# Dequantised weights moved from GpSimd to VectorE, residual sums placed behind the norm, and a new order of steps in a twelve-block decoder

## The edit

- GpSimd no longer dequantises `wt`. VectorE does it in three parts of 256 columns, as `(q - 7.5) * scale`, behind stream 0's gatherings of experts 4, 5 and 6 of the first mixture. The factor 1/7.5 is applied where the low-rank product is added, in the same two instructions as before. The counts waited for go from 4 to 5.
- GpSimd's `xs = x + bias` waits until VectorE has written the block's `xn`.
- In the attention blocks without a window, ScalarE's four copies of the turned probabilities (L598) stand in another order: before, `exp0 exp1 copy0 exp2 copy1 exp3 copy2 copy3`; after, `exp0 exp1 copy0 exp2 exp3 copy1 copy2 copy3`.
- `TURNS` and `HUMS` are new throughout. The number of matmuls of zeros that `HUMS` turns on is 110 before (65 and 45) and 110 after (63 and 47).

```diff
@@ TURNS: how many steps of each stream an engine takes in turn (lists for PE, ACT, DVE, POOL)
-TURNS = [[0, 4, 2, 1, 2, 1, 3, 4, 2, 6, 1, 1, 1, 1, 3, 4, 2, 4, 1, 1, 4, 3, 1, 1, 2, 5, 5, 1, 3, 2, 2, 9, 13, 1, 1, 5, 1,
...
+TURNS = [[0, 8, 8, 2, 1, 6, 1, 6, 6, 4, 1, 2, 1, 6, 1, 1, 3, 1, 7, 3, 4, 6, 3, 3, 10, 1, 2, 7, 1, 3, 1, 1, 3, 3, 2, 2, 4,
...
@@ -462,6 +460,7 @@
             if name == "L2x_bo":
                 pool.wait_ge(late_set, 3)
             pool.wait_ge(bias_in, 16)
+            pool.wait_ge(*at("xn_ready", 1))
             a, n = BAT[name]
             nc.gpsimd.tensor_tensor(z.xs, z.x, wide_bias[:, a:a + n], ALU.add).then_inc(z.sem["xs_ready"], 1)
 
@@ -593,10 +592,10 @@
                         pv = z.p[:, t, 0:4 * c.nk]
                         nc.scalar.activation(pv, pv, ACT.Exp, scale=c.scale).then_inc(z.sem["p_ready"], 1)
                     yield
-                if t >= 1 and not c.window:
-                    act.wait_ge(*at("pt_psum", t))
-                    nc.scalar.copy(z.pT[0:c.nk, t - 1, :, :].rearrange("p j s -> p (j s)"),
-                                   z.bank[t - 1][0:c.nk, :]).then_inc(z.sem["pt_ready"], 1)
+                for q in {1: (0,), 3: (1,), 4: (2, 3)}.get(t, ()) if not c.window else ():
+                    act.wait_ge(*at("pt_psum", q + 1))
+                    nc.scalar.copy(z.pT[0:c.nk, q, :, :].rearrange("p j s -> p (j s)"),
+                                   z.bank[q][0:c.nk, :]).then_inc(z.sem["pt_ready"], 1)
                     yield
             if c.kind == "top":
                 act.wait_ge(*at("vr_psum", 1))
@@ -1080,6 +1079,9 @@
 
                         split_rows_dve(dve, e + 1)
                         yield
+                    if m.name == "L0_ffn" and z.i == 0 and 4 <= e < 7:
+                        stored_weights_dve(dve, e - 4)
+                        yield
                 return
             gates = l3_gates_dve(dve, at, z) if m.name == "L3_ffn" else iter(())
             if m.name == "L0_ffn":
@@ -1163,20 +1165,21 @@
         def weights_l1_dve(dve, at, z):
             if z.i == 0:
                 dve.wait_ge(lora_psum, 1)
-                dve.wait_ge(lora_set, 2)
-                nc.vector.tensor_tensor(wt[:, 0:512], wt[:, 0:512], z.bank[0], ALU.add).then_inc(lora_set, 1)
-                nc.vector.tensor_tensor(wt[:, 512:768], wt[:, 512:768], z.bank[1][:, 0:256], ALU.add).then_inc(lora_set, 1)
+                dve.wait_ge(lora_set, 3)
+                nc.vector.scalar_tensor_tensor(out=wt[:, 0:512], in0=wt[:, 0:512], scalar=1.0 / 7.5, in1=z.bank[0],
+                                               op0=ALU.mult, op1=ALU.add).then_inc(lora_set, 1)
+                nc.vector.scalar_tensor_tensor(out=wt[:, 512:768], in0=wt[:, 512:768], scalar=1.0 / 7.5,
+                                               in1=z.bank[1][:, 0:256], op0=ALU.mult, op1=ALU.add).then_inc(lora_set, 1)
                 yield
 
         def weights_l1_pool(pool, at, z):
-            if z.i == 0:
-                pool.wait_ge(lora_in, 32)
-                nc.gpsimd.tensor_scalar(wt[:, :], qw, 1.0 / 7.5, -1.0, ALU.mult, ALU.add).then_inc(lora_set, 1)
-                pool.wait_ge(lora_set, 1)
-                nc.gpsimd.tensor_tensor(wt[:, :], wt[:, :], scl[:, :], ALU.mult).then_inc(lora_set, 1)
-                yield
-
-
+            yield from ()
+
+        def stored_weights_dve(dve, i):
+            dve.wait_ge(lora_in, 32)
+            part = slice(i * 2 * D, (i + 1) * 2 * D)
+            nc.vector.scalar_tensor_tensor(out=wt[:, part], in0=qw[:, part], scalar=-7.5, in1=scl[:, part], op0=ALU.add,
+                                           op1=ALU.mult).then_inc(lora_set, 1)
 
         def l1_first_pe(pe, at, z, blk):
             if blk:
@@ -1899,9 +1902,9 @@
                 pe.wait_ge(setup_v, 5 * len(ROW_PARTS))
                 if z.i == 0:
 
-                    pe.wait_ge(lora_set, 4)
+                    pe.wait_ge(lora_set, 5)
             if name == "L1_ffn":
-                pe.wait_ge(lora_set, 4)
+                pe.wait_ge(lora_set, 5)
                 pe.wait_ge(loaded["L2_ffn"], 16)
             if name == "L2_attn":
                 pe.wait_ge(setup_g, 10)
```

More of the change, by code:

```diff
@@ L178 @@
 V_BIAS = ["L0x", "L1a", "L1x", "L2a"]
-TURNS = [[0, 4, 2, 1, 2, 1, 3, 4, 2, 6, 1, 1, 1, 1, 3, 4, 2, 4, 1, 1, 4, 3, 1, 1, 2, 5, 5, 1, 3, 2, 2, 9, 13, 1, 1, 5, 1,
[18 rows of a table removed]
-HUMS = ['10001000000010110000010010010111100110011001011001010011111100010101110110000000000000000000000000000010010000000001011011111000000000000100001000000000000101010101000001000000010110000001101010110100111',
-        '01010010000000010010100001000011100000000111110010100101000100000010000000000000000000010000000001000000000000000000000101000101000000000000100000000000000000010101000111001010101101000000000100010010011']
+TURNS = [[0, 8, 8, 2, 1, 6, 1, 6, 6, 4, 1, 2, 1, 6, 1, 1, 3, 1, 7, 3, 4, 6, 3, 3, 10, 1, 2, 7, 1, 3, 1, 1, 3, 3, 2, 2, 4,
[16 rows of a table added]
+HUMS = ['00001100000000010000000001111110100101111011011100011111110100100001010101000010000000000000000000000011001000010000011011111000000100000000100000000000100000010010110001010000000001100000001110010000111',
+        '10110010000000010101000100000100100000001011101110000101111100000000000000000000000000010000000000000000000000000000000001100010001000000000000000000000100000010010100001000000011010000001010100111110111']
 HUM_START = 10
```

## The computation

```python
def _layernorm(x, axis=-1, eps=1e-05):
    m = jnp.mean(x, axis=axis, keepdims=True)
    v = jnp.var(x, axis=axis, keepdims=True)
    return (x - m) / jnp.sqrt(v + eps)
...
x = x + _L0_attn_ref(_layernorm(x, axis=-1), ...)    # window attention, then a feed-forward
x = x + _L0_xattn_ref(_layernorm(x, axis=-1), ctx_1024, ctx_1024, ...)
x = x + _L0_ffn_ref(_layernorm(x, axis=-1), ...)     # mixture of 8 experts, 512 wide
x = x + _L1_attn_ref(_layernorm(x, axis=-1), ...)
x = x + _L1_xattn_ref(...)
x = x + _L1_ffn_ref(...)                             # uses the stored (quantised) weights
...                                                  # L2: attn, xattn, ffn; L3: attn, xattn
x = x + _L3_ffn_ref(_layernorm(x, axis=-1), ...)     # mixture of 8 experts, 256 wide

# the weights of L1_ffn, six matrices of 128x128
def _dequant(q, scale):
    w = q.astype(jnp.float32) / 7.5 - 1.0
    return w * jnp.repeat(scale, GROUP, axis=1)

def _qlora_linear(x, q, scale, bias, la, lb):
    w = _dequant(q, scale)
    base = jnp.einsum('btd,od->bto', x, w) + bias
    lora = jnp.einsum('btr,or->bto', jnp.einsum('btd,rd->btr', x, la), lb)
    return base + lora
```

## Baseline

| what | value |
| --- | --- |
| time, median of 3 runs | 252.69 us (251.97 to 253.38) |
| the profiled execution's time | 252.6 us |
| its span on the slowest core (core 7) | 250.8 us |
| spans of the 8 cores | 247.7 to 250.8 us |
| PE busy | 232.1 us (93%) |
| VectorE busy | 157.8 us (63%) |
| ScalarE busy | 130.5 us (52%) |
| GpSimd busy | 42.0 us (17%) |
| chain that ended last: PE, DVE, issue, POOL | 62%, 23%, 6%, 3% |

### One profiled run, no edit

How to read it: one execution, slowest core, us unless ns; L and a number is a source line. 1 busy time by engine, 2 the same in 40 slices (tenths; PEclk the granted TensorE clock), 3 DMA queues, 4 the chain that set the end, 5 groups by cost and what they waited for, 6 DMA issues and landing times.

```text
span 250.8 us, 5204 instructions; the slowest of 8 cores (247.7 to 250.8 us)
## 1 busy us (share of the span) xinstructions
PE 232.1 (93%) x1996; PEld 169.9 (68%) x1996; DVE 157.8 (63%) x487; ACT 130.5 (52%) x322; POOL 42.0 (17%) x94
## 2 busy tenths in 40 slices
PE   7989899999999998799999999779999979989993
PEld 2556466589999985375677664447697865749993
DVE  4276896737566457995664457987597245655553
ACT  2555574275666623784864534846268744425230
POOL 3044500500000012001021321002443220110000
PEclk9999999999999999999999999799999999999998
DMA  6999999400000009500000000000000000000000
GB/s 136 303 314 337 335 320 329 149 3 0 0 3 1 0 0 313 194 3 0 3 3 0 4 0 0 0 3 3 0 3 1 4 0 0 3 0 0 0 0 25
DMA packets 3919, 17.49 MB, mean 70 GB/s; under 512 B 563, under 2 KB 1459, under 8 KB 3126
## 3 DMA queue, kind: packets, MB, share of 16 engines
q1 hardware_dynamic: 3894, 17.16, 21.3%
HBM read 17.02 MB, written 0.13 MB: 68 GB/s over the span
## 4 chain that ended last, share of the span: by engine, by line
PE 62%; DVE 23%; issue 6%; POOL 3%; DMA 3%; ACT 1%; SPq 1%; DVEq 0%; POOLq 0%
PE ps L934 9%; PE ps L981 9%; PE ps L982 8%; DVE smx L618 4%; PE ps L547 4%; PE ps L430 4%; PE ps L539 4%; DVE p L622 3%; DMA small<-in_small 3%; POOL rstd L411 2%; PE ps L442 2%; PE ps L505 2%; PE ps L1209 1%; PE ps L1488 1%; PE ps L1213 1%
## 5 line engine op out<-in xcount | busy, mean ns | idle before, releaser
L411 POOL TENSOR_TENSOR rstd<-mv,neghalf 128x1 f32<-128x1 f32 x34 | 18.7, 551 | 149.5 <-DVE mv L407 144.1
L430 PE MATMUL ps<-zeros_bf 128*128 128x512 bf16 x110 | 34.1, 385 | 0.0
L981 PE MATMUL ps<-xnT,w_all 128*128 128x256 f32 x96 | 29.1, 385 | 0.0
L982 PE MATMUL ps<-xnT,w_all 128*128 128x256 f32 x96 | 28.6, 379 | 0.0
L934 PEld LDWEIGHTS ps<-w_all,hT 128*128 128x128 f32 x192 | 26.7, 191 | 2.1 <-DVE acc L1143 0.4
L934 PE MATMUL ps<-w_all,hT 128*128 128x128 f32 x192 | 27.3, 276 | 0.0
L594 ACT ACTIVATE p<-p 128x308 f32<-128x308 f32 (+1 forms) x32 | 17.5, 546 | 14.3 <-DVE p L622 13.9
L539 PE MATMUL ps<-consts,p 128*128 128x128 f32 (+1 forms) x128 | 20.6, 287 | 3.8 <-ACT p L594 3.4
L1027 ACT ACTIVATE sg<-ps,gate_half 128x256 f32<-128x256 f32 x32 | 15.2, 474 | 14.6 <-PE ps L982 14.4
L539 PEld LDWEIGHTS ps<-consts,p 128*128 128x128 f32 (+1 forms) x128 | 14.1, 145 | 11.3 <-ACT p L594 10.0
L618 DVE TENSOR_REDUCE smx<-ps 128x4 f32<-128x308 f32 (+1 forms) x32 | 18.1, 575 | 4.6 <-PE ps L505 4.4
(11 more groups left out here) (308 smaller groups left out, 429.5 us busy)
## 6 DMA issues: line engine op xcount, KB each, us to landing
w_all<-in_w SPq DMA_DIRECT2D x4, 1536.0 KB, 17.6
w_all<-in_w SPq DMA_DIRECT2D x1, 3076.0 KB, 12.8
w_all<-in_w SPq DMA_DIRECT2D x1, 2048.0 KB, 30.1
w_all<-in_w SPq DMA_DIRECT2D x5, 256.0 KB, 22.7
w_all<-in_w SPq DMA_DIRECT2D x1, 768.0 KB, 27.1
w_all<-in_w SPq DMA_DIRECT2D x1, 512.0 KB, 7.2
wide_bias<-in_wide_bias SPq DMA_DIRECT2D x1, 384.0 KB, 8.0
wt<-in_qw SPq DMA_DIRECT2D x1, 384.0 KB, 22.7
```

Source lines behind the costliest of these rows:

```text
L411: nc.gpsimd.tensor_tensor(z.rstd, z.mv[:, 1:2], neghalf[:, :], ALU.pow).then_inc(z.sem["rstd"], 1)
L430: nc.tensor.matmul(z.bank[bank][:, a:512], zeros_bf[:, 0:128], zeros_bf[:, a:512], start=True, stop=True)
L981: nc.tensor.matmul(gate_ps, m.weights(j, "gate"), xnT_all[:, :], start=True, stop=True)
L982: nc.tensor.matmul(value_ps, m.weights(j, "value"), xnT_all[:, :], start=True, stop=True).then_inc(z.sem["both_psum"], 1)
```

## Expected

The prediction took the kernel for a long chain of blocks through the engines, with TensorE setting the pace inside the mixtures. 252.7 - 0.65 - 0.6 - 0.2 = 251.25 us; predicted 251.2 us, range 248.9 to 253.2 us.

## Timing with the edit

Change in run time: -1.0%.

The kernel after took 250.14 us (250.04 to 250.21 in the executions compared) against 252.61 us before: a ratio of 0.990, with a 95% interval of 0.9865 to 0.9935. The profiled execution took 250.04 us, its slowest core (core 4) had a span of 248.2 us, and the eight spans were 247.1 to 248.2 us, against 247.7 to 250.8 us before. So the slowest core gained 2.6 us, while the fastest gained 0.6 us. Executions in which the cores of one die showed a much lower granted clock, and took longer for it, are left out of every comparison of times.

The account below looks back on a forecast made before the run.

Parts of the forecast that it names:

- The stall at the first mixture's norm: Ahead of the first mixture: stream 1's xn falls from 0.96 to 0.30 us without GpSimd's dequantising, taking about 0.65 us off.
- The three instructions in the mixture: First mixture: three added VectorE instructions, near 0.42 us each, 1.25 us in all, fit into VectorE's idle time; counted 0.
- The late sums: Blocks' norms: moving 12 sums of x and bias behind the norm gives at most about 1.0 us; counted 0.6 us.
- The loss that the prediction feared: Norms: late sums hold back the other stream's rstd by up to 0.45 us; with bad interleaving 2.5 us; slower 0.14.
- The order of the copies: ScalarE's copies in attention blocks: the last exponential leaves earlier, the second copy later; counted 0.
- the new interleaving: New order of the two streams' steps, same number of zero matmuls: either way by about 1 us; counted 0.2 us gain.

## Afterwards

### Why the prediction came out as it did

The forecast was 251.2 us, from a sum of 0.65 + 0.6 + 0.2 = 1.45 us taken off 252.7; measured were 250.14 us, 2.5 us below before. The direction held and the time lay in the range, but partly by luck: the computing part of the program gained 1.05 us where the sum has 1.45, and nearly half of the measured gain came from the end of the kernel, which the sum leaves out.

**The main cause.** Two things of about equal size. First, the program itself is about 1.05 us shorter at full clock: from stream 0's norm of the second block to the last gathering (called the path here) it took 222.39 us before and an estimated 221.34 us after. With the three changes of the code but the old order of steps the path was 222.09 us. So the code carries 0.30 us of the 1.05, and the new order of steps and of zero matmuls the other 0.75. Within the code the parts, each measured alone in the old order, were 0.58 us gained by the move of the stored weights off GpSimd, 0.25 gained by the late sums and 0.48 lost by the copies. Second, on the slowest core the end of the kernel, from the start of the last gathering to the end of the output's store, took 3.12 us instead of 4.30. The slowest core before had both this long end and a fallen granted clock. The clock's fall in the third level's attention block (L2_attn), present on the slowest core of both kernels, brought the gain of the computing part there to 1.20 us.

**The stall at the first mixture's norm** (forecast 0.65 us). Right. With the weights on VectorE alone, the xn ahead of the mixture took 0.35 instead of 0.96 us, and the time from stream 1's norm of the mixture to its norm of the next block shrank by 0.58 us on every core, from 50.48 us. In the kernel after it was 50.01 us, 0.47 shorter; why the new order has 0.1 us less of it stays open. The Trainium skill's "SBUF — State Buffer", section "SBUF: two separate sides", says that VectorE and GpSimd share a pair of ports that one instruction, the one that starts first, holds to its end while the other blocks. On the blocking the trace agrees: the xn that began at 45.64 us ended 0.08 us behind GpSimd's 0.83 us instruction, and the same was seen when the weights were put behind the mixture. On who holds the ports, the recorded starts don't agree: the xn was recorded 0.05 us ahead of GpSimd's instruction, and it was still the one that waited.

**The three instructions in the mixture** (forecast 0). Right: they took 0.42 us each, and with them alone the mixture gave back none of the 0.58 us.

**The late sums** (forecast 0.6 us). Right in kind, but mis-sized: with them alone the path fell by 0.25 us. The step counted 12 sums with half on the path at 0.17 us each. Only six xn were stretched, by 0.12 us each (0.47 against 0.35 us), and five were cured. The 0.17 came from an xn of 0.30 us that was read as the undisturbed one; it began 0.09 us before VectorE's instruction ahead of it had ended, and an xn that follows a wait and meets no instruction of GpSimd takes 0.35 us. In the new order five of 0.47 us are left, since a sum released by its own stream's xn can run into the other stream's. The loss that the prediction feared, late sums that hold back the other stream's rstd, wasn't seen: with them alone no part of the path at full clock grew.

**The order of the copies** (forecast 0) **and the new interleaving** (0.2 us). The forecast took the copies for neutral. Alone they cost 0.48 us in the second level's attention block (L1_attn), since two copies in a row stood ahead of stream 0's work for the next block. The new order takes that back: with all three code changes but the old order the path was 222.09 us, and with the new order about 221.34. So copies and order together gave about 0.27 us net (0.75 - 0.48). That this is near the 0.2 forecast is luck, as it is the difference of two larger effects. By blocks, against the kernel with the code changes in the old order, the new order gave 0.48 us in L1_attn, 0.24 in L2_attn, 0.22 in L2_xattn and 0.38 in L2_ffn, and took 0.30 in L3_attn, 0.17 in L1_ffn and 0.10 in the first mixture. Which waits it shortened in these blocks wasn't looked into.

**The end of the kernel** (not in the sum). The prediction reasoned from one core's chain as if all cores were alike, and followed it only to the last gathering. Of the 40 core traces of kernels with the old order of steps (the kernel before and four with code changes alone), 13 had a span that ended 4.0 us or more after the start of the last gathering, the others 2.8 to 3.4 us. In all 13 a packet of the instruction queue began 1.4 to 2.4 us behind that start, inside the output's store; in none of the other 27 did it (three had it 0.3 to 0.5 us behind the start, with 3.2 to 3.4 us). In 24 core traces with the new order no tail was over 3.1 us, and no packet began behind that start. With all code changes but the old order, three of eight cores still had the long tail, so it goes with the order, not with the weights or the sums. The packet is the last large one (16 KB) of each core. With the old order it began anywhere from 6 us ahead of the last gathering to 2.4 us behind it. With the new order it began 6.5 to 8.8 us ahead on 22 of 24 cores, and 4.2 and 0.2 us ahead on the other two. So the new order moved it clear of the store; why the order shifts it, and why it varies from core to core, wasn't tried. Total times do not separate this, since they spread too much on the later chips: the kernel with the old order and all code changes and the one with the new order and the old copies both had a ratio of 0.994 to before. The Trainium skill's "Runtime: NRT & Kernel Launch", section "Instruction fetch mechanics", says that each engine's sequencer refills its instructions in blocks of 16 KiB through a DMA queue of its own; this packet's 0.02 MB agrees.

**The clock** (not in the sum). The granted clock fell to 0.50 (1.2 GHz) between 158 and 167 us on 2 of 8 cores before and on 8 of 8 after. It cost 0.8 to 0.9 us before and 0.5 to 0.9 after, against the one core of the new order that kept it (24.94 us for L2_attn). As the slowest core had the fall in both, it hardly touched the comparison; but the new order's other cores lost about half of what they had gained (a path near 221.9 us instead of 221.34). The fall goes with the new order, but not with it alone: it came on 23 of 24 cores with the new order, and also on 7 of 8 with the old order and the weights moved. Over all executions a mean granted clock of 0.995 or more was kept by 153 of 352 cores of the kernel before, by 18 of 80 with the weights moved alone, and by 14 of 168 of two kernels with the new order (the weights put back, the copies put back). Ahead of the fall TensorE had been busy 4.10 of 5 us and then 1.17 of 2 on core 4 of the kernel after; core 3 of the kernel with the old copies had 3.34 of 5 and 1.53 of 2 and kept its clock, while core 4 of that kernel had 3.41 of 5 and lost it. What tips it stays open.

### What to carry to other kernels

Before moving work between VectorE and GpSimd, look for instructions of VectorE that take longer than their like and end with one of GpSimd's: that is the time to be had, and it is whole only if the instruction is waited for. A change in a queue's inner order (here the copies) is to be judged together with the interleaving it stands in, since it can cost 0.48 us in one and give 0.09 us in another. And where the metric is the slowest core, cut every core's trace at the same points: the ends and the clocks of single cores can carry as much as the change, and a chosen point that itself moves (here 0.40 us) makes a gain that isn't one.

### What the runs showed of the hardware that was not expected

- A single instruction-queue packet inside the last store made the time from the last gathering to the end 4.0 to 4.9 us instead of 2.8 to 3.4. Behind the store's bursts of up to 317 GB/s a trickle of 5 to 20 GB/s went on for about 0.9 us on the slowest core before. That looks like one of 16 DMA engines finishing late, but this reading was not tested.
- A small instruction of VectorE is held as well: ahead of the first mixture a product of 128x8 took 1.47 us beside GpSimd's 1.80 us instruction and 0.17 us alone, ending 0.02 us behind it. The instruction ahead of it, which reads PSUM, lay beside the same one of GpSimd and was not held (0.23 us, as later without it). Timeline before:

```profile
46.61 1.80 POOL L1176 TENSOR_TENSOR wt<-wt,scl 128x768 f32<-128x768 f32 x1
46.70 0.23 DVE L885 TENSOR_SCALAR router<-ps,router_max 128x8 f32<-128x8 f32 x1
46.96 1.47 DVE L887 TENSOR_TENSOR router<-router,consts 128x8 f32<-128x8 f32 x1
...
49.00 0.23 DVE L885 TENSOR_SCALAR router<-ps,router_max 128x8 f32<-128x8 f32 x1
49.26 0.17 DVE L887 TENSOR_TENSOR router<-router,consts 128x8 f32<-128x8 f32 x1
```

- The same program's stretches repeat to about 0.02 us over cores and chips wherever the clock is full, so effects of 0.1 us can be read from single traces that the total time, which spread by 2 us and more, can't show.
